# Which engine makes the first chunk's low weight rows in a graph kernel

## The edit

`WL_DVE` is the number of a step's chunks whose low weight rows (`lo_rows[:, q, 2, :]`) VectorE makes. It goes from 1 to 0, so ScalarE makes them for both chunks, each right after the high row of the same chunk, and VectorE's loop over `range(WL_DVE)` is empty.

```diff
     Q = 2
     FURTHER = 2
-    WL_DVE = 1
+    WL_DVE = 0
```

## The computation

```python
# x (3125, 256) f32; src, dst: 50000 edges, dst sorted; edge_weight (50000,)
def L0(X):                                   # weighted aggregation, then linear
    msgs = edge_weight[:, None] * X[src]
    return segment_sum(msgs, dst, 3125) @ W.T + b

def gcn_layer(x0, x, W):                     # mean aggregation, residual mix, linear
    agg = segment_sum(x[src], dst, N) / max(degree, 1)[:, None]
    return (0.1 * x0 + 0.9 * agg) @ W

x = layernorm(x + L0(x))
x = layernorm(x + five times relu(gcn_layer(x0, ., W1)))   # x0: the x that enters
```

## The kernel as it stood

| what | value |
|---|---|
| time, median of 3 | 1574.21 us |
| the profiled execution's own time | 1575.55 us |
| its span in the profile | 1573.4 us |
| TensorE (PE) busy | 1420.3 us, 90% |
| VectorE (DVE) busy | 963.2 us, 61% |
| ScalarE (ACT) busy | 592.7 us, 38% |
| GpSimd (POOL) busy | 170.1 us, 11% |
| chain that ended last, by engine | PE 68%, DVE 14%, issue 9%, ACT 5% |

### Its profile

One profiled execution on the slowest core, in us unless ns is written; L12 is line 12 of the kernel. 1 busy time (PEld: TensorE's weight loads), 2 busy tenths in 40 slices (PEclk: granted clock), 3 DMA queues, 4 the chain that ended last, 5 costly groups with the idle time before them and its releaser, 6 DMA issues.

```text
span 1573.4 us, 32047 instructions
## 1 busy us (share of the span) xinstructions
PE 1420.3 (90%) x8398; PEld 798.8 (51%) x8399; DVE 963.2 (61%) x2947; ACT 592.7 (38%) x1667; POOL 170.1 (11%) x703
## 2 busy tenths in 40 slices
PE   3777999999999989988479999999999999999996
PEld 2422455555555555555344555555555555555553
DVE  6566899999999998988747675122222222223434
ACT  1567777777677766665131101111111111110000
POOL 2422222222211111111000000000000000000000
PEclk9999999999999999999579999999999999999998
DMA  3001232333333333435431000111110111121012
GB/s 107 1 0 23 76 62 55 59 60 64 68 67 74 75 72 71 78 72 93 129 117 36 24 23 20 36 35 36 36 36 18 36 36 36 36 111 42 20 36 99
DMA packets 195455, 85.59 MB, mean 54 GB/s; under 512 B 168175, under 2 KB 194019, under 8 KB 194950
## 3 DMA queue, kind: packets, MB, share of 16 engines
q1 hardware_dynamic: 195334, 84.25, 22.5%
HBM read 31.85 MB, written 11.40 MB: 27 GB/s over the span
## 4 chain that ended last, share of the span: by engine, by line
PE 68%; DVE 14%; issue 9%; ACT 5%; DVEq 1%; DMA 1%; ACTq 1%; POOLq 0%; POOL 0%; SPq 0%
PE ps L1034 41%; PE ps L941 5%; PE ps L1008 5%; PE ps L938 5%; PE ps L944 5%; PE ps L961 5%; DVE h L747 4%; DVE lo_rows L732 2%; DVE key_rows L734 2%; ACT lo_rows L528 2%; ACT wadj L541 1%; DVE lo_rows L738 1%; PE ps L474 1%; ACT adj L544 1%; DVE wadj L720 1%
## 5 line engine op out<-in xcount | busy, mean ns | idle before, releaser
L1034 PE MATMUL ps<-adj,xs 128*128 128x448 f16 x3500 | 677.8, 354 | 13.4 <-DVE xs L804 13.4
L1034 PEld LDWEIGHTS ps<-adj,xs 128*128 128x128 f16 x3500 | 343.9, 98 | 326.3 <-issue 18.1
L961 PE MATMUL ps<-y,wadjT 128*128 (+2 forms) x1875 | 246.4, 280 | 12.1 <-DMA wadjT<-wadj 3.3
L938 PE MATMUL ps<-key_rows,lo_rows 128*128 128x400 f16 x658 | 221.6, 337 | 36.7 <-DVE key_rows L734 30.3
L528 ACT ACTIVATE lo_rows<-lo_rows,scal 128x128 f16<-128x128 f16 x658 | 232.7, 398 | 43.0 <-DVE lo_rows L732 42.8
L941 PE MATMUL ps<-key_rows,lo_rows 128*128 128x400 f16 x658 | 222.6, 338 | 19.9 <-ACT lo_rows L528 11.0
L855 DVE TENSOR_TENSOR mean<-ps,inv 128x448 f32<-128x448 f32 x70 | 43.7, 624 | 310.2 <-PE ps L1034 306.4
L607 ACT ACTIVATE hT<-x0T 128x448 f16<-128x448 f32 x70 | 40.4, 577 | 488.3 <-DVE x0T L857 488.3
L944 PE MATMUL ps<-key_rows,lo_rows 128*128 128x400 f16 x658 | 221.4, 336 | 1.0
L961 PEld LDWEIGHTS ps<-y,wadjT 128*128 128x128 f16 (+1 forms) x1875 | 178.9, 100 | 82.8 <-issue 26.6
L747 DVE TENSOR_TENSOR h<-ps,h 128x512 f32<-128x512 f32 (+1 forms) x325 | 204.4, 658 | 10.5 <-PE ps L961 10.4
(11 more groups left out here) (119 smaller groups left out, 689.2 us busy)
## 6 DMA issues: line engine op xcount, KB each, us to landing
x0T<-x0T_scratch SPq DMA_DIRECT2D x35, 448.0 KB, 3.9
inv<-inv_scratch SPq DMA_DIRECT2D x28, 224.0 KB, 3.9
wadjT<-wadj SPq DMA_TRANSPOSE x200, 2.7
x_scratch<-h SPq DMA_DIRECT2D x5, 640.0 KB, 2.9
x0T_scratch<-x0T_ring SPq DMA_DIRECT2D x25, 128.0 KB, 2.1
h<-x_scratch SPq DMA_DIRECT2D x1, 3200.0 KB, 10.3
h<-in_x SPq DMA_DIRECT2D x1, 3072.0 KB
adj_scratch<-adj SPq DMA_DIRECT2D x1, 1600.0 KB, 5.7
```

What stands on the lines that cost most here:

```text
L938: nc.tensor.matmul(ps[:, CNT + side, 0:NB * WIN], lo_rows[s][:, q, 0, :], keys, start=first, stop=True, skip_group_check=True)
L961: last = nc.tensor.matmul(to, wadjT[p % SLOTS][0:rows, b - PIECES[p][0], a, :], y[0:rows, d * 2 + c, :], start=(n == 0), stop=(n == 2))
L1034: last = nc.tensor.matmul(ps[:, AGG + n % 2 * 2 + k, 0:GW], xs[:, layer % 2, b, c, k * P:(k + 1) * P], adj[:, g * GH:(g + 1) * GH, b, :], ...
```

## Timing with the edit

Run time went up by 2.7%.

| | before | after |
|---|---|---|
| time, median | 1574.19 us (1573.01 to 1575.94, 4 runs) | 1618.41 us (1617.29 to 1619.95, 4 runs) |
| span of the profiled execution | 1573.4 us | 1617.1 us |
| VectorE busy | 963.2 us | 925.3 us |
| ScalarE busy | 592.7 us | 682.1 us |

The change made the kernel slower by 44 us: the ratio is 1.0272, with a 95% interval from 1.0259 to 1.0284. The share of the chain that ended last and that runs through VectorE fell from 14% to 7% of the span, and VectorE is busy 38 us less. Neither made the kernel faster.

A forecast was written before the change was run, and what follows sets the result against it. The prediction took the closed ring of ScalarE and TensorE, not busy VectorE, as the bound. Added rows of 95 us less 70 and 15 leave 10 us; uneven slack and VectorE's relief made it +15: 1589 us, range 1565 to 1608.

The forecast's parts named there:

- this ring: While the adjacency is built: ScalarE copies a window, makes the next weight rows, and waits for TensorE's last product before copying again.
- VectorE's 95% of busy time: Between 250 and 400 us VectorE is busy 142.38 of 150 us; it looks like the limit, ScalarE only 110.94.
- forecast slower: Whole kernel: chance 0.7 of slower by over 0.2%, 0.1 within 0.2%, 0.2 faster by over 0.2%.
- the slack: ScalarE's wait for TensorE's last product: 0.79 us per window, of which 0.36 us is slack, 70 us over 196 windows.
- 95 us of added rows: On ScalarE: 329 scaled rows entering from VectorE at 0.29 us each, 95 us.
- the sum: Adjacency stage: 95 - 70 - 15 leaves 10 us; with uneven slack and VectorE's relief, put at +15 us.
- The term for the crowded windows: Early windows: ScalarE's 43.0 us wait for one-hot rows was estimated to hide another 15 us of added rows.
- The side remark: Windows of one or two steps: last weight row about 0.2 us later, up to 39 us over 196 windows.
- VectorE's relief: At most 81 us leave VectorE, shortening only stretches where ScalarE's lengthened ring is not already the limit.
- The strongest way to the other side: VectorE paces most windows; a third of 81 us returns, about 1550 us; chance of faster by over 0.2%: 0.2.

## Looking back

### Why the prediction missed the size

**The main cause, as measured.** ScalarE and TensorE work in a closed ring: ScalarE copies a finished window out of PSUM, then makes the next window's weight rows, TensorE multiplies them, and only after its last product may ScalarE copy again. The stage runs in 196 windows of one or more steps, and the change gives ScalarE one more row of 0.29 us in each step. In a one-step window that row lies in the ring, where only 0.10 us of slack was; such a window went from 2.38 to 2.57 us (102 of them). In a window of two steps the first step's added row lies in the ring with no slack, and the second's falls into ScalarE's wait; the median went from 3.53 to 3.82 us (78 of them). In all, the 195 distances between the windows' copies add up to 44.3 us more, against 44.2 us between the measured times. With the copy of the counts moved out of the ring, the same ScalarE work took 1564.96 us, 0.9919 of the kernel before; with a pass added to the old kernel inside the ring it took 1610.10 us, and with that pass in ScalarE's wait 1583.57 us.

**Direction and limit: right.** The prediction named this ring, took VectorE's 95% of busy time for no limit, and forecast slower. It did not see that a window of two steps waits on the last row of its first step, and not on its last row.

**The step that failed: the slack.** Of 95 us of added rows, the sum let 70 us vanish in ScalarE's wait for TensorE and 15 us in its wait for one-hot rows in the crowded early windows, and ended at +15 us. The 70 us came from a mean: 154.1 us of waiting over 196 windows is 0.79 us each, less 0.33 us of product and 0.1 us of signals leaves 0.36 us. But the typical one-step wait is 0.62 us. The mean is lifted by long waits (up to 2.2 us) and by windows of two steps (median 0.90 us). The floor of a one-step window is 0.52 us, not 0.43, since there are 0.06 us from row to product and 0.12 us from product to copy beside the product's 0.34 us. So the common window had 0.10 us to give. A window of two steps gave up 0.30 us, but only for the row of its second step.

Over the stage the wait before the copy fell from 154.1 to 133.5 us: 21 us absorbed, where the sum had 70. That net figure hides a move: every 16 windows, where the loop over pairs of blocks turns, ScalarE pauses, and most of these pauses (14 us) stood ahead of the weight rows before the change and stand ahead of the copy after it. In the 171 windows away from these turns the wait fell by 32 us. The term for the crowded windows was too large as well: the wait for one-hot rows fell by 24 us, but 14 us of that are the moved pauses, and only 9 us lie in the crowded windows and the first rows. Together the waits took in 44 us, where the sum had 85. ScalarE's busy time rose by 89 us, which leaves 45 us; the span grew by 43.7 us.

**The side remark that came closer.** The prediction also read one window of the timeline and said that a window of one or two steps would get its last weight row "about 0.2 us later, up to 39 us over 196 windows". Then the averaged sum outweighed it. The size was near for the windows, 0.19 us for one step and 0.29 us for two. For the row itself it was not: in a one-step window late in the stage, the last row starts 1.66 us after the copy instead of 1.36, 0.30 us later. The remark does not say where its 0.2 us comes from, so its closeness may be luck.

**What kept the forecast low.** VectorE's relief was expected to shorten some stretches. It did, by little, mostly in the crowded windows: without VectorE's pass for the low rows at all, and with nobody making them, the kernel took 1567.26 us (ratio 0.9938), 10 us less, and with VectorE's load put back into the changed kernel it took 1632.05 us, 13 us over the change. The strongest way to the other side, 1550 us because VectorE paces most windows, would have needed about 25 us from that relief.

**A page's rule.** The Trainium skill, "Perfetto Trace Analysis", section "Identifying the Most-Contended Engine", advises to find the engine of the highest occupancy and to optimize it first. For TensorE that section takes the busy time of the weight loads as one of its measures, here 81.21 of 150 us in the middle of the stage, so VectorE, with 142.38 us, was the engine it points to. Taking 329 of VectorE's passes away (81 us of busy time) gave 0.6%, so the trace does not agree; here the order of a ring decided, not occupancy.

### What to carry to other kernels

Before work is moved to the less busy engine, find the loop of waits that paces a typical iteration and ask whether the work lands inside it; ScalarE was busy 74% of the time here and had 0.10 us to give in a one-step window. Read the slack from each common kind of iteration: take its last wait down to its floor of latencies, and follow what that wait hangs on. Do not read it from a sum of waits divided by a count. And where a ring binds, work that nobody in it needs soon belongs in the ring's wait: one copy moved behind the rows was worth some 56 us.

### What the runs showed of the hardware that was not expected

In these runs a pass on partitions 64 to 127 did not overlap with its neighbours on all 128 partitions. On ScalarE it started 0.43 us after the row ahead, and the next row 0.42 us after it, where full rows are 0.29 us apart; its own length (0.40 us) was the same. On VectorE such a pass of 0.25 us held the next start back by 0.28 us, where a full row of the same length is followed after 0.16 or 0.17 us. Whether the number of partitions, their position or the other tile causes it was not tried.

A ScalarE pass of 128 elements without a scale from a tile took 0.31 us and held the engine for 0.20 us, against 0.40 and 0.29 us with one.
